# Token routing of the first half in one block of attention unit 8, expert weights doubled on the chip, second half in one block

### What is the reference?

```
x: (4, 1024, 128) f32, 4096 tokens
k, q, v = x Wk^T, x Wq^T, x Wv^T       16 heads of 8; layernorm on each head of k and q
att = softmax(causal(q k^T * scale))
x1 = layernorm(x + (att v) Wo^T + bo)
probs = sigmoid(x1 router_w^T + expert_bias)         160 experts
top_w, top_idx = top_k(probs, 8); top_w = 2.5 * top_w / (sum(top_w) + 1e-9)
routed = sum over the 8 chosen e of top_w[e] * (silu(x1 w_gate[e]^T) w_down[e]^T)
shared = silu(x1 w_gate_shared^T) w_down_shared^T
out = layernorm(x1 + routed + shared)
```

### What does the change do?

The first half's routing is one block in unit 8, after tile 8 of the unit. There TensorE, ScalarE and VectorE leave attention and go through the same routine that the second half uses, with PSUM rooms taken from attention's score banks. The running sum over the experts is one scan instruction in place of seven shifted additions, and the sigmoid is ScalarE's own function with a table load on each side. All 128 scatters of the first half are placed beside attention from there on. For the second half `route` and `dispatch` become one block; w_down is loaded once, and ScalarE copies it into the other half of the free axis before it is transposed; a ring of four rooms instead of three takes the loads. 18 instead of 12 scatters of the second half are issued ahead of `experts`. At the start of `experts` two memsets move from VectorE to GpSimd, and `weights.fill` runs after step 3.

```diff
-NE_UNIT = 48
-CHUNK_AT = (4 * NE_UNIT + 8, 5 * NE_UNIT + 8, 8 * NE_UNIT + 8, 8 * NE_UNIT + 23)
-PLAN_AT = 9 * NE_UNIT + 4
-PLACE_AT = tuple(PLAN_AT + 9 + 5 * c for c in range(HCHUNKS))
-SCATTER_FROM = 9 * NE_UNIT + 20
+PAUSE_AT = (2 * GROUPS, 8)
...
+class RoutingRooms:
+        self.tiles_need, self.upto, self.base = (self.oT[:, n * EXPERTS:(n + 1) * EXPERTS] for n in range(3))
+        self.ps_oT = pair[:, 0, :]
+        self.ps_y = pair[:, 1, :]
+        self.ps_xT = xT
+        self.ps_r = logits.rearrange("p b (a e) -> p (b a) e", a=2)
+        self.ranks_in = [pair, logits]
...
+    def root(self, pool, g):
+        half = g // HCHUNKS
+        m = self.rooms[half]
+        pool.wait_ge(self.mv_ready, g + 1)
+        pool.tensor_scalar(m.var[:, :], m.mv[:, :, 1], EPS, None, ALU.add).then_inc(self.var1_ready, 1)
+        pool.wait_ge(self.var1_ready, half + 1 + g + 1)
+        pool.wait_ge(self.x1_ready, g)
+        pool.tensor_tensor(m.rstd[:, :], m.var[:, :], m.power[:, :], ALU.pow).then_inc(self.rstd1_ready, 1)
+
+    def scatter(self, pool, half, n):
+        t, k = divmod(n, TOPK)
+        if n % (CT * TOPK) == 0:
+            pool.wait_ge(self.idx_ready, HCHUNKS * half + n // (CT * TOPK) + 1)
+        pool.indirect_dma_start(self.xs, bass.IndirectOffsetOnAxis(ap=self.idx_in[:, HTILES * half + t, k:k + 1], axis=0),
+                                self.x1_tok[:, HTILES * half + t, :], None).then_inc(self.scattered[half], 16)
+
...
+    def act_step(self, act, half, new, old, late):
+        m = self.rooms[half]
+        if new is not None:
+            g = HCHUNKS * half + new
+            act.wait_ge(self.o_chunk_turned, g + 1)
+            act.wait_ge(self.y_ready, g)
+            act.copy(m.oT[:, :], m.ps_oT).then_inc(self.oT_ready, 1)
+            if late:
+                if new == 0:
+                    for n in range(late.AHEAD):
+                        late.double(act, n)
+                late.keep(act, 1 if new else 2)
+        if old is not None:
+            g = HCHUNKS * half + old
+            act.wait_ge(self.x1_turned, g + 1)
+            act.wait_ge(self.routed, g)
+            act.copy(m.x1T[:, :], m.ps_xT).then_inc(self.x1T_ready, 1)
+            if late:
+                late.keep(act, 2)
+            act.wait_ge(self.z_ready, g + 1)
+            act.wait_ge(self.experts_found, g)
+            act.activation(m.p[:, :, :], m.z[:, :, :], ACT.Sigmoid).then_inc(self.p_ready, 1)
+            if late:
+                late.keep(act, 1)
+
+    def dve_step(self, dve, half, new, old):
+        nc, m = self.nc, self.rooms[half]
+        if new is not None:
+            g = HCHUNKS * half + new
+            dve.wait_ge(self.y_ready, g + 1)
+            dve.wait_ge(self.xb_ready, g + 1)
+            dve.wait_ge(self.x1_ready, g)
+            nc.vector.tensor_tensor(m.r[:, :, :], m.ps_y.rearrange("p (a e) -> p a e", e=P), m.x_res[new][:, :, :], ALU.add
+                                    ).then_inc(self.r_ready, 1)
+            dve.wait_ge(self.r_ready, g + 1)
+            for a in range(CT):
+                done = nc.vector.bn_stats(m.stats[:, a, :], m.r[:, a, :])
+            done.then_inc(self.stats_made, 1)
+            dve.wait_ge(self.stats_made, g + 1)
+            dve.wait_ge(self.var1_ready, half + 1 + g)
+            for a in range(CT):
+                done = nc.vector.bn_aggr(m.mv[:, a, :], m.stats[:, a, :])
+            done.then_inc(self.mv_ready, 1)
+        if old is not None:
+            o = HCHUNKS * half + old
+            dve.wait_ge(self.routed, o + 1)
+            dve.wait_ge(self.p_ready, o)
+            nc.vector.tensor_tensor(m.z[:, :, :], m.ps_r[:, :, 0:EXPERTS], self.eb_row[:, :].unsqueeze(1).to_broadcast([P, CT, EXPERTS]),
+                                    ALU.add).then_inc(self.z_ready, 1)
+        if new is not None:
+            dve.wait_ge(self.rstd1_ready, g + 1)
+            for a in range(CT):
+                done = nc.vector.tensor_scalar(self.x1_tok[:, g * CT + a, :], m.r[:, a, :], m.mv[:, a, 0:1], m.rstd[:, a:a + 1],
+                                               ALU.subtract, ALU.mult)
+            done.then_inc(self.x1_ready, 1)
+        if old is not None:
+            dve.wait_ge(self.p_ready, o + 1)
+            self.choose(dve, half, old)
+
...
+        nc.vector.tensor_tensor_scan(m.upto, m.tiles_need, m.tiles_need, 0.0, ALU.add, ALU.add).then_inc(own.sem, 1)
+        own.note("scanned")
+        own.wait(dve, "scanned")
+        nc.vector.scalar_tensor_tensor(m.base, m.tiles_need, -2.0, m.upto, ALU.mult, ALU.add).then_inc(own.sem, 1)
...
+    def dve_all(self, dve, half):
+        for new, old in STAGES:
+            self.dve_step(dve, half, new, old)
+        self.plan(dve, half)
+        for c in range(HCHUNKS):
+            self.place(dve, half, c)
+        self.name_tiles(dve, half)
+
+    def pe_step(self, pe, half, new, old, late):
+        nc, m, ident = self.nc, self.rooms[half], self.cst[:, C_ID:C_ID + P]
+        if new is not None:
+            g = HCHUNKS * half + new
+            pe.wait_ge(self.oT_ready, g)
+            for a in range(CT):
+                done = nc.tensor.transpose(m.ps_oT[:, a * P:(a + 1) * P], self.o_tok[:, g // CPB, g % CPB * CT + a, :], ident)
+            done.then_inc(self.o_chunk_turned, 1)
+            if late and new:
+                late.turn(pe, 1)
+            pe.wait_ge(self.oT_ready, g + 1)
+            pe.wait_ge(self.r_ready, g)
+            for a in range(CT):
+                done = nc.tensor.matmul(m.ps_y[:, a * P:(a + 1) * P], m.oT[:, a * P:(a + 1) * P], self.wT[:, 3 * P:4 * P], start=True, stop=True)
+            done.then_inc(self.y_ready, 1)
+            if late and not new:
+                late.turn(pe, 2)
+        if old is not None:
+            o = HCHUNKS * half + old
+            pe.wait_ge(self.x1_ready, o + 1)
+            pe.wait_ge(self.x1T_ready, o)
+            for a in range(CT):
+                done = nc.tensor.transpose(m.ps_xT[:, a * P:(a + 1) * P], self.x1_tok[:, o * CT + a, :], ident)
+            done.then_inc(self.x1_turned, 1)
+            if late:
+                late.turn(pe, 2)
+            pe.wait_ge(self.x1T_ready, o + 1)
+            pe.wait_ge(self.z_ready, o)
+            for a in range(CT):
+                done = nc.tensor.matmul(m.ps_r[:, a, 0:EXPERTS], m.x1T[:, a * P:(a + 1) * P], self.rwT[:, :], start=True, stop=True)
+            done.then_inc(self.routed, 1)
+            if late:
+                late.turn(pe, 1)
+
...
+    def pe_all(self, pe, half, late):
+        done_before, total = HCHUNKS * (half + 1), self.rooms[half].ps_xT[:, 0:EXPERTS]
+        for new, old in STAGES:
+            self.pe_step(pe, half, new, old, late)
+        pe.wait_ge(self.x1T_ready, done_before)
+        for c in range(HCHUNKS - 1):
+            self.count(pe, total, HCHUNKS * half + c, c == 0, False)
+        pe.wait_ge(self.oT_ready, done_before)
+        pe.wait_ge(self.r_ready, done_before)
+        self.rank(pe, half, 0)
+        pe.wait_ge(self.z_ready, done_before)
+        self.rank(pe, half, 1)
+        if late:
+            late.turn(pe, 1)
+        self.count(pe, total, done_before - 1, False, True).then_inc(self.counted, 1)
+        for c in range(2, HCHUNKS):
+            if late:
+                late.turn(pe, 4)
+            pe.wait_ge(self.base_moved, HCHUNKS * half + c - 1)
+            self.rank(pe, half, c)
+
+
...
+STAGES = ((0, None), (1, 0), (2, 1), (3, 2), (None, 3))
...
-                    early.pool(pool, NE * u + GH * m)
-                    if NE * u + GH * m >= SCATTER_FROM:
-                        for _ in range(1 if j >= CT * c else 2):
-                            if early.scatters < HTILES * TOPK:
-                                early.scatter(pool, early.scatters)
-                                early.scatters += 1
+                    if (u, GH * (m + 1)) == PAUSE_AT:
+                        for n in range(HCHUNKS):
+                            routing.root(pool, n)
+                        pool.wait_ge(xs_cleared[0], 16 * UNITS // HALVES)
+                    elif (u, GH * (m + 1)) > PAUSE_AT:
+                        for n in islice(scatters, 1 if j >= CT * c and u > PAUSE_AT[0] else 2):
...
-                        early.act(act, NE * u + k)
+                        if (u, k) == PAUSE_AT:
+                            act.preload_act_table_set("sigmoid_and_others")
+                            for new, old in STAGES:
+                                routing.act_step(act, 0, new, old, None)
+                            act.preload_act_table_set("natural_log_exp_and_others")
...
-                        early.dve(dve, NE * u + k)
+                        if (u, k) == PAUSE_AT:
+                            routing.dve_all(dve, 0)
...
-                        early.pe(pe, NE * u + k)
+                        if (u, k) == PAUSE_AT:
+                            bank.after(pe, ("o", u - 1, 1))
```

(119 more changed lines are left out.)

762 lines of the change are left out of this document (174 added, 588 removed).

### What does the profiler show before the change?

The page is one execution under the profiler, slowest core; times in us unless marked ns, Lnnn a source line. Parts: engine busy times, 40 slices in busy tenths (PEclk is TensorE's granted clock), DMA queues, the critical chain, the costliest instruction groups (busy, mean ns, idle before and its releaser), DMA issues. The chain is left out here.

```text
span 1330.0 us, 25357 instructions
## 1 busy us (share of the span) xinstructions
PE 944.8 (71%) x8308; PEld 524.5 (39%) x8308; DVE 866.1 (65%) x2350; ACT 745.8 (56%) x1655; POOL 665.0 (50%) x736
## 2 busy tenths in 40 slices
PE   6718999978898677999985756999989999400000
PEld 3303334433343323333422645766666666300000
DVE  1759888876887687888821753664436777655544
ACT  3620577745575333677784434999989999400000
POOL 5000123212122112678885723777747777767775
PEclk9965799967799676899998877999989999855555
DMA  4683034513243040444455777999989999532111
GB/s 130 214 283 97 18 109 133 155 44 115 71 145 109 1 139 9 140 147 148 137 159 131 204 174 189 305 323 327 324 290 315 310 312 320 190 111 60 57 57 47
DMA packets 165274, 217.83 MB, mean 164 GB/s; under 512 B 63924, under 2 KB 95384, under 8 KB 165144
## 3 DMA queue, kind: packets, MB, share of 16 engines
q1 hardware_dynamic: 136856, 136.49, 32.8%
q0 software_dynamic: 28288, 79.73, 19.6%
HBM read 96.33 MB, written 119.54 MB: 162 GB/s over the span
## 5 line engine op out<-in xcount | busy, mean ns | idle before, releaser
L1033 ACT ACTIVATE prob<-ps_s 128x512 f32<-128x512 f32 (+3 forms) x768 | 326.0, 493 | 215.3 <-PE ps_s L1165 210.4
L1072 DVE TENSOR_REDUCE top<-ps_top 128x1 f32<-128x512 f32 (+3 forms) x768 | 377.8, 549 | 87.1 <-PE ps_top L1155 67.3
L1819 POOL DMA_INDIRECT rows<-expert_out,idx_out x256 | 250.7, 979 | 89.9 <-issue 77.6
L1150 PE MATMUL ps_top<-k,q 56*128 56x512 bf16 (+3 forms) x768 | 246.7, 372 | 61.5 <-DVE top L1072 30.4
L1165 PE MATMUL ps_s<-q,k 56*128 56x512 bf16 (+3 forms) x768 | 231.6, 354 | 20.8 <-ACT prob L1033 14.0
L1961 DVE TENSOR_SCALAR w_st<-w_all 128x192 f32 x640 | 138.9, 277 | 126.5 <-PE ps_d L2051 120.5
L998 POOL TENSOR_SCALAR_AFFINE_SELECT prob<-prob 128x512 f32<-128x512 f32 x128 | 81.5, 636 | 210.0 <-ACT prob L1033 208.6
L1180 PE MATMUL ps_o<-prob,v_now 128*32 128x512 f32 (+3 forms) x1536 | 178.1, 540 | 0.9 <-ACT oT L1021 0.6
L1165 PEld LDWEIGHTS ps_s<-q,k 56*128 56x128 bf16 x768 | 68.0, 96 | 190.8 <-ACT prob L1033 141.1
L1913 POOL DMA_INDIRECT expert_in<-x_tok,idx_in x116 | 114.8, 989 | 56.8 <-issue 40.0
L2036 PE MATMUL ps_xgT<-cst,xg 128*128 128x128 f32 x640 | 106.9, 290 | 29.9 <-DMA xg<-expert_in 23.6
(11 more groups left out here) (247 smaller groups left out, 1091.7 us busy)
## 6 DMA issues: line engine op xcount, KB each, us to landing
expert_in<-zeros POOLq DMA_DIRECT2D x16, 2560.0 KB, 14.0
xg<-expert_in SPq DMA_DIRECT2D x160, 256.0 KB
expert_out<-y SPq DMA_DIRECT2D x160, 256.0 KB
q<-q_split SPq DMA_DIRECT2D x32, 224.0 KB
k<-k_split SPq DMA_DIRECT2D x32, 224.0 KB
o_tok<-L_ffn_w_down SPq DMA_DIRECT2D x54, 128.0 KB, 2.9
expert_in<-x_tok,idx_in POOLq DMA_INDIRECT x256
rows<-expert_out,idx_out POOLq DMA_INDIRECT x256
```

The costliest lines, as they stand in the source:

```text
L1033: act.activation(prob[:, k % PROBS, 0:n], ps_s[k % BANKS][:, 0:n], ACT.Exp).then_inc(prob_ready, 1)
L1072: nc.vector.reduce_max(top[:, h, col:col + 1], ps_top[n % BANKS][:, 0:w], AX.X).then_inc(top_taken, 1)
L1150: done = nc.tensor.matmul(ps_top[n % BANKS][:, 0:w], q6[g][half, h // 2, i * P:(i + 1) * P], k6[g][half, h // 2, j0:j0 + w], start=True, s ...
L1819: pool.indirect_dma_start(self.rows[t % self.ROWS][:, k, :], None, ys, bass.IndirectOffsetOnAxis(ap=idx_out[:, t, k:k + 1], axis=0)).then_ ...
```

### How fast was the old version?

| | before |
|---|---|
| median of 3 runs | 1342.16 us (1337.66 to 1344.8) |
| profiled execution | 1331.71 us, span 1330.0 us |
| busy, share of the span | TensorE 71%, VectorE 65%, ScalarE 56%, GpSimd 50% |
| last exponential of attention ends | 711.05 us |
| first and last copy of expert weights | 717.58 us, 820.54 us |
| first copy of a step's weights in `experts` | 826.0 us |

### What did the forecast say?

The prediction took VectorE to nearly bound attention, and both touched stretches to lie on the path to the end. From 1342 us it took 29 us in attention and 22 us in the second stretch: 1291 us, range 1268 to 1320 us.

### Faster or slower?

The edit saved 5.8% of the run time.

| | before | after |
|---|---|---|
| median, 4 runs each | 1342.07 us | 1262.47 us (1261.46 to 1270.87) |
| ratio, after over before | | 0.9424, 95% interval 0.9384 to 0.9464 |
| profiled execution | 1331.71 us | 1261.46 us |
| VectorE busy in the span | 866.1 us | 840.1 us |
| last exponential of attention ends | 711.05 us | 666.42 us |

The kernel is 5.8% faster. The stages account for it within the two profiled executions, which lie 70.3 us apart: attention is 44.6 us shorter, the second half's routing 27.4 us, and the rest is 1.6 us longer. The medians lie 79.6 us apart, because the profiled execution of before, at 1331.7 us, was faster than all of its timed ones in this comparison (1337.7 to 1344.8 us). Stages are compared by their places in the profiles.

What follows compares the result with a forecast made beforehand.

Steps and rivals of the forecast that it cites:

- threaded routing costs attention: First half's routing in attention, 270 to 550 us: 320 ScalarE instructions would take 178 us at full rate, so threading costs 102 us.
- block costs attention: First half's routing as one block: 47 us to the last sigmoid, 21 plan and placings, 5 edges, some 73 us.
- gain in attention: Attention: replacing threaded routing of about 102 us by a block of some 73 us gains about 29 us.
- gain in the second half's stretch: Between 717 and 822 us: the stretch falls from 105 to 83 us, 22 us gained.
- expert steps and after: Expert steps and final gathers: they only shift in time, with no gain or loss.
- the shared bank and many small handovers, not VectorE's work, are what goes: Attention: the reason given for its gain of about 29 us when threaded routing becomes a block.
- the engine that nearly bounds attention: Attention at full clock: VectorE, busy 31.4 of 35 us while ScalarE issues 65 instructions, nearly bounds it.
- the chain up to the last sigmoid: Block in attention: first copy of oT to last sigmoid takes 47 us, as in the second half's routing.
- the rival: Block costs 115 us, second stretch stays 105 us: about 1355 us; no chance of its own, slower by over 0.5% 0.07.
- chain of 68 us: Second half's stretch: the routing chain takes 68 us and ends the stretch, with only remaining weight groups behind it.
- the tail behind it: Second half's stretch, after the chain: about 14 weight groups still to turn, some 15 us.
- the weight traffic: Second half's stretch: a single w_down load cuts two of every five small packets' worth of traffic; TensorE stops waiting for weights.

### Why was the prediction right in direction and short in size?

The forecast was faster, 1291 us (1268 to 1320), a gain of 51 us; measured were 1262.47 us, a gain of 79.6 us by the medians, of which the profiled executions show 70.3 us.

The main cause of the outcome is attention, 44.6 us shorter. The first half's routing now has less VectorE work (worth 24.0 us when it is taken out of the threaded form alone), and it runs as one block, not threaded (19.8 us more). The second half's stretch gives 27.4 us: some 9 from loading w_down once, the other 18 from joining its two blocks and what came with that.

What failed in the forecast are three sizes in its sum and one reason:

| term | forecast | measured |
|---|---|---|
| threaded routing costs attention | 102 us | 110.4 us |
| block costs attention | 73 us | 66.6 us |
| gain in attention | 29 us | 43.8 us to unit 14, 44.6 us at its end |
| gain in the second half's stretch | 22 us | 27.4 us |
| expert steps and after | 0 | 1.6 us longer |
| medians against profiled executions | 0 | 9.3 us more |

1. **The reason given for attention's gain.** The forecast said that "the shared bank and many small handovers, not VectorE's work, are what goes". This step failed. The kernel before, still threaded, but choosing experts without the add and the reciprocal and with one scan in place of seven additions, shortens attention by 24.0 us and took 1321.87 us, ratio 0.9856. The four reciprocals of 128x640, 4.14 us each and 16.6 us in all, are the larger part of the work cut. Put back into the block, reciprocal and add cost 17.0 us. So over half of attention's 43.8 us is VectorE's work by the first reading (24.0 us, and 19.8 for the form), two fifths by the second (17.0 us, and 26.8 for the form, of which 3 to 4 are likely the seven additions). The wrong reason did not shift the sum by itself, since both of its attention terms were read from stretches that hold their own kind of sigmoid. The forecast also took VectorE for the engine that nearly bounds attention; at full pace it is busy 50.0 of 57.0 us, and TensorE 53.8.

2. **What threading costs.** The forecast had 102 us, from eight windows of 35 us against a rate of 63 ScalarE instructions in each. The kernel after with the first half's steps and scatters left out takes 405.0 us to the same point, before takes 515.4 us: 110.4 us. The term was 8 us short. At full pace there are 105 instructions in 57.0 us, 64.5 in 35, which gives 4 us more in the same windows; and the windows began at 270 us, while the stretch from 260 to 270 us is slow already (ScalarE busy 4.1 of 10 us, against 7.5 in the 10 us before it).

3. **What the block costs.** The forecast had 73 us: 47 for the chain up to the last sigmoid, 21 for plan and placings, 5 for draining, table loads and a slow clock. Measured are 66.6 us more than without routing. The chain was the oversized part. It was read from the second half's routing, which shares TensorE with the expert weights; in the block nothing of that kind is in its way, and it takes 35.4 us (381.37 to 416.76 us). In the second half of the same kernel, where the same routine turns weights between its steps, it takes 43.0 us, from the first line to the end of the second:

```profile
671.51 0.58 ACT L561 COPY second_oT<-ps_pair 128x512 f32<-128x512 f32 x1
...
713.72 0.74 ACT L576 ACTIVATE second_p<-second_z 128x640 f32<-128x640 f32 x1 [1.00 <-DVE second_z L602]
```

   After the block's chain VectorE needs another 24.2 us (to 441.0 us) for the last choice, plan and placings, 3 us more than forecast, and some 7 us are edges. TensorE's granted clock was 0.50, its lower level, in 435:445 us, after a block in which it was busy 33.0 of 65 us, and 1.00 again from 450 us. So the rival, a block that costs 115 us by a slow refill, was off. Half and full clock are 1.2 and 2.4 GHz, the two levels that the Trainium skill gives, page "TensorE: Matmul & The Clock Gate", section "What's actually happening"; the trace agrees, with 0.50 and 1.00 as its lowest and highest rows. Neither 66.6 nor 110.4 us holds the 5 us that attention loses in unit 3 of the kernel after, while GpSimd adds the bias to the residual rows in one go (4.94 us) ahead of masking probabilities: the run without routing has that gap as well. Against a steady 28.5 us for each unit the block with it costs 72.5 us and threading 116.3. The forecast had no term for it.

4. **Why the block beats threading at equal work.** With light work on both sides routing adds 86.4 us threaded and 66.6 us in the block. That the handovers and the clock make the difference is argued from the traces and not shown. The second disturbed stretch of the light threaded kernel, and the block of after (us from and to, span, then busy us of TensorE, its weight loads, VectorE, ScalarE and GpSimd, clock, DMA share, GB/s):

```profile
406.00:522.00 116.00, 88.24 (x663) 40.74 (x663) 84.77 (x254) 49.15 (x111) 30.47 (x38) 0.75 0.25 77
```
```profile
380.00:445.00 65.00, 32.97 (x220) 24.98 (x220) 52.00 (x214) 12.55 (x23) 8.76 (x13) 0.71 0.13 44
```

   VectorE is busy 73% of the first and 80% of the second. Threaded, it waits more, and for longer in all, and TensorE spends 116 us at a mean clock of 0.75, where after spends 65 us at 0.71. How the 20 us divide between the clock and the waits was not tried.

5. **The second half's stretch.** The forecast had 105 us falling to 83, a gain of 22; from attention's last exponential to the first expert step it went from 114.9 to 87.5 us, a gain of 27.4. The forecast's chain of 68 us was right: from the first copy of oT to VectorE's end of the tile list it took 67 us (671.5 to 738.8). Too large was the tail behind it, about 14 groups of weights in 15 us; 7 groups were left, and the last copy ended 9.5 us later. It named the weight traffic first; a single w_down load is worth 9.4 us put into the kernel before by itself (1330.46 us, ratio 0.9933) and 8.9 us taken out of the kernel after. The other 18 us belong to the joined block, its order of turns, the ring of four and the scatters moved away together: gone are a pause of 10.1 us in ScalarE's weight copies at the boundary between the two blocks and 14.6 us in which VectorE waited for ranks queued on TensorE behind weights not yet loaded. Which of those parts carries how much was not taken apart.

6. **The rest.** Expert steps and gathers only shifted, as forecast: 504.0 us before, 505.6 us after. Another 9 us between the forecast's terms and the medians come from no stage that the change touches: the profiled execution of before was 10.4 us under its median, after's 1.0 us. Where before's other executions spent them is not on record; the stage from the first expert step on took anything from 501.8 to 515.1 us in the profiled executions of six kernels with nearly the same code there. Without these 9 us the forecast would have stayed inside its range (1342 - 70 = 1272 us), by an error of 19 us all the same.

### What carries over to other kernels?

Before judging whether work is better threaded or in a block, list its instructions on the bounding engine by mean duration: one op of 4.14 us on a tile where its neighbours take 0.5 to 0.8 us is worth replacing in either form (24.0 us threaded and 17.0 us in the block here), and a block needs the table load of 1.28 us on each side only once for four chunks. Where the busiest engines have little idle time, try the block: here it saved 20 us of 86 at equal work. Take the price of a chain from a stretch where nothing else shares its engines, 35 us and not 47 here. Preparation moved out of the block still lands on some engine: four additions in one go on GpSimd cost attention 5 us. On an in-order engine, put what another engine waits for ahead of work that waits for a load, and don't put a block boundary into a stream of loads.

### What did the runs show of the hardware that was not expected?

TensorE's clock in the last unit of attention differed between profiled executions whose code there is the same, and with it the end of attention by 7 to 9 us. In the run without routing, TensorE waited 3.6 us for the guard rows (DMA), a small operand that the scores of the next unit need, beside a zero fill with a DMA share of 0.96, and then stayed at half clock, 0.50 in every window of 5 us from 586 to 616 us. Windows of 5 us of that run:

```profile
576.00:581.00 5.00, 2.91 (x26) 0.41 (x18) 0.00 (x0) 1.65 (x4) 0.00 (x0) 1.00 0.96 271
581.00:586.00 5.00, 2.33 (x7) 0.50 (x7) 0.00 (x0) 2.88 (x7) 0.16 (x1) 0.79 0.05 17
586.00:591.00 5.00, 4.63 (x24) 1.46 (x27) 0.55 (x2) 2.73 (x10) 1.16 (x3) 0.50 0.01 3
```

From unit 14's last copy of oT to that of unit 15 this run took 34.4 us (584.56 to 618.92), after 25.2 us (642.38 to 667.60). In the run with w_down loaded twice the clock was 0.50 in 634:637 us without such a wait before it, 1.00 in the same window of after, and attention ended 6.8 us later. In this last unit VectorE has almost nothing left to do. At full clock TensorE and ScalarE are about equally busy (19.9 and 19.6 of 24 us in 628:652 us of after); at half clock TensorE is busy 27.9 of 30 us and ScalarE 17.8 (586:616 us of the run without routing), so TensorE sets the pace.
